# Coefficient rows of an expert pair: one indirect DMA issued by GpSimd in place of two broadcast DMAs issued by SP

## The chip, the cores and the metric

The kernel runs on one NeuronCore of a Trainium2 chip. The metric is the device time of one execution in microseconds. The core has five engines with queues of their own: TensorE (PE in the rows; PEld is its weight load), VectorE (DVE), ScalarE (ACT), GpSimd (POOL) and SyncE (SP, which here only issues DMAs). They wait for each other through semaphores.

## What is computed

The input is 16 x 256 = 4096 tokens of 128 values, float32. They are normalised by layer norm, and then two branches are computed and multiplied. One is a spectral filter with an error-correcting code (it is done before the stage that matters here). The other is a mixture of experts, cut to what matters:

```
coef = zeros((T, 64)).at[arange(T)[:, None], topk_idx].add(topk_w)   # 8 of 64 experts per token
g = einsum('th,ehi->tei', x, Wg)
u = einsum('th,ehi->tei', x, Wu)
h = silu(g) * u * coef[:, :, None]
moe_out = einsum('tei,eih->th', h, Wd)
shared = silu(x @ SWg) * (x @ SWu) @ SWd
return (moe_out + shared).reshape(orig_shape)
```

The output is x + s * silu(moe_out + shared), where s is the result of the first branch. T is 4096, there are 64 experts with 64 hidden values each, and the shared expert has 128.

## The kernel before

**Start.** Rows are loaded, normalised, transposed and split in a high and a low part (fp32 products are made of three fp32r matmuls). The router's scores, the choice of experts and the filter follow. The coefficients are transposed to one row per expert and written to a DRAM tensor `coef_by_expert` of 64 x 4096 (lines 320 to 326, issued by SP). On the way the kernel counts which experts any token uses (lines 478 to 496 on TensorE, 970 to 982 on VectorE): `nact` is their number, and `order` is one row that lists them. Both are written on VectorE, and `order_ready` tells the others. Only the experts in use are computed, two at a time.

**The stage with the experts.** A pair of experts fills the 128 partitions: 64 hidden values of the one, 64 of the other. The tokens are worked in two halves of 2048, each half in four blocks of 512 (`HB` is 4). For each half, pair 0 is the shared expert; then come the pairs of listed experts, pair 1, 2 and so on. Pair and block give the number n = 4k + b. For each n:

- TensorE makes gate and up (`gate_up`, lines 549 to 556; six matmuls), ScalarE silu of the gate (`silu`, line 769: sg), VectorE the product with up from PSUM (`times_up`, line 1006: mt).
- GpSimd multiplies mt with the coefficient row of the token block (`weigh`, line 1185: ht). Pair 0 takes a tile of ones instead.
- ScalarE rounds ht to its high part (`high`, line 764: hh), VectorE subtracts to get the low part (`low`, line 993: hl), and TensorE multiplies with Wd and adds in PSUM (`down`, three matmuls), three blocks later.

The orders are written out by hand. VectorE's order in a pair is mt(0), hl(3 of the pair before), mt(1), hl(0), mt(2), hl(1), w_l of the next pair, mt(3), hl(2) (`pair`, lines 1009 to 1015). ScalarE's is alike with sg and hh, and w_h after hh(1). mt, ht and gu_ps have two buffers each by the parity of b. Weights of the next pair go through one buffer, `raw`: SP loads it once w_l of the pair before is done (`load_next`, line 378), ScalarE makes w_h (line 754), VectorE w_l (line 987), and TensorE's next pair waits for w_l (line 589).

**The coefficient rows.** `cb` are two buffers of 128 x 2048, used in turn. For each pair SP issues two DMAs (`load_coefs`, line 347), each of which reads one row of 2048 coefficients and writes it to 64 partitions. It issues them behind the weights of the same pair, and waits for `h_ready`, that is for GpSimd's multiplies of the pair before the last (line 380). In the first half it also waits until all coefficients are in DRAM (line 372). GpSimd waits for `cb_in0` or `cb_in1` ahead of the first multiply of a pair (lines 1198 and 1203). SP also loads weights and rows for one pair beyond the last of each half, which nobody uses.

**Loops.** `later_pairs` (line 291) is a loop with four pairs written out in it, each in a nested condition; the number of pairs is read into a register by each engine (`value_load` of nact).

Of the kernel before, what the change touches and what calls it, by code (L numbers as in the profile page):

```python
# [5 lines left out]
ALU = mybir.AluOpType  # L6
# [45 lines left out]
def recurrent_block_kernel(nc, x, const, w_el, wle_pad, bel_col, router_t, e_bias, wgu, wd, shared, out):  # L52
# [18 lines left out]
    with ExitStack() as ctx:  # L71
# [3 lines left out]
        def sem(name):  # L75
            return ctx.enter_context(nc.semaphore(name))
# [88 lines left out]
        place = sb("place", [NE, NE])  # L165
        order = sb("order", [1, NE + 4 * UN * PAIR], I32)
# [98 lines left out]
        order_ready = sem("order_ready")  # L265
        sw_h_ready = sem("sw_h_ready")
# [20 lines left out]
        def pairs(n_active):  # L287

            return (n_active + 1) // 2
# [19 lines left out]
        def _(sp):  # L309
# [18 lines left out]
            n_pairs = pairs(sp.value_load(nact[0:1, 0:1], min_val=1, max_val=NE))  # L328
# [16 lines left out]
            def load_coefs(h, chosen, b):  # L345
                for m, e in enumerate(chosen):
                    sp.dma_start(cb[b][m * DI:(m + 1) * DI, :],
                                 coef_dram[bass.ds(e, 1), h * HALF:(h + 1) * HALF].to_broadcast([DI, HALF])
                                 ).then_inc(H[h][f"cb_in{b}"], 16)

# [6 lines left out]
            for h in range(2):  # L357
# [7 lines left out]
                if h == 1:  # L365

                    sp.wait_ge(o["h_ready"], (n_pairs + 1) * HB)
                    sp.wait_ge(o["cb_in0"], (n_pairs + 2) // 2 * 32)
                    sp.wait_ge(o["cb_in1"], (n_pairs + 1) // 2 * 32)
                if h == 0:  # L370
                    for c in range(NCH):
                        sp.wait_ge(coeft_out[c], 32)
                load_coefs(h, chosen, 0)

                def load_next(k, b):

                    chosen = experts(k + 1)
                    sp.wait_ge(s["w_l_ready"], k)
                    load_weights(h, chosen)
                    sp.wait_ge(s["h_ready"], k * HB)  # L380
                    load_coefs(h, chosen, b)

                load_next(1, 1)
                if h == 1:
                    store_results(0)
                later_pairs(sp, n_pairs, lambda k, i, u: load_next(k, u % 2))
# [6 lines left out]
        def _(pe):  # L393
# [99 lines left out]
            def list_experts():  # L493
                pe.wait_ge(place_ready, 1)
                pe.matmul(listing[0:1, 64:64 + NE], cst[0:NE, C_EIDX:C_EIDX + 1], place[:, :],
# [108 lines left out]
            n_pairs = pairs(pe.value_load(nact[0:1, 0:1], min_val=1, max_val=NE))  # L604
# [27 lines left out]
        def _(act):  # L632
# [167 lines left out]
            n_pairs = pairs(act.value_load(nact[0:1, 0:1], min_val=1, max_val=NE))  # L800
# [481 lines left out]
```

## Time and profile before

| | us |
|---|---|
| median of 3 runs | 447.26 |
| lowest and highest | 446.82, 447.95 |
| profiled execution, its own time | 447.76 |
| span from first to last instruction in it | 445.9 |
| first multiply with coefficient rows starts at | 113.68 |

The profile is of one execution. Its span is 1.86 us shorter than that execution's own time, which also has what lies around the first and the last instruction. A row of the timeline has the start and the length in us, the engine, the line, the operation with its output and inputs, the sizes, how many instructions are merged (x2), and in brackets the idle time of the engine before it with what ended it. SPq is SP's queue: the time of a DMA row there is the time of its issue, not of its transfer. In the waits, "POOL ht L1185 <- DVE mt L1006" is time in which GpSimd stood idle ahead of line 1185 until VectorE's line 1006 was done. A VectorE instruction may begin, by the rows, shortly before the one before it ends, as they are pipelined.

### The profile page before, as it was taken

The numbers are of one execution on the slowest core, as the hardware profiler recorded it, in microseconds if no ns is written. First come the engines' busy times: TensorE is split into PE (matmuls) and PEld (weight loads), VectorE is DVE, ScalarE is ACT, GpSimd is POOL, SyncE is SP. The second block draws the span as 40 slices with busy tenths as digits, with TensorE's granted clock in tenths as the row PEclk, the third lists the DMA queues.
The fourth block names the chain that finished last, engine by engine and source line by source line (L and its number), as shares of the span: only waits on it lengthen the run. The fifth ranks groups of instructions, "written<-read, shape, count | busy, mean of one in ns | idle before, by whom it ended". The sixth has DMA issues, their size and how long they took to land.

```text
span 445.9 us, 7120 instructions
## 1 busy us (share of the span) xinstructions
PE 373.5 (84%) x1571; PEld 293.7 (66%) x1572; DVE 329.4 (74%) x700; ACT 230.9 (52%) x426; POOL 245.6 (55%) x194
## 2 busy tenths in 40 slices
PE   0690748678999999999999998899999999999994
PEld 0680746456777767776777776677767777677772
DVE  5995399936677776767777778867777776777777
ACT  1670453525465655556555555555565555555562
POOL 1330556205566666676666754566766667566661
PEclk9995557969899999999999999999999999999999
DMA  8000000224656655576556655666765567655662
GB/s 253 17 0 0 2 1 1 48 49 100 133 130 159 148 116 126 135 158 139 118 123 155 152 124 112 147 183 131 167 140 119 124 146 154 129 121 132 157 149 94
DMA packets 36611, 51.20 MB, mean 115 GB/s; under 512 B 22896, under 2 KB 29680, under 8 KB 31984
## 3 DMA queue, kind: packets, MB, share of 16 engines
q1 hardware_dynamic: 36592, 50.99, 49.5%
q8 instruction: 6, 0.10, 0.1%
q14 instruction: 13, 0.11, 0.1%
HBM read 47.83 MB, written 3.15 MB: 114 GB/s over the span
## 4 chain that ended last, share of the span: by engine, by line
PE 31%; DVE 24%; issue 16%; POOL 15%; ACT 8%; DMA 3%; SPq 1%; DVEq 1%; ACTq 0%; POOLq 0%
POOL ht L1185 14%; PE gu_ps L397 9%; PE gu_ps L399 7%; PE gu_ps L398 7%; DVE mt L1006 6%; ACT hh_all L764 5%; DVE w_l L987 4%; PE y_ps L397 2%; PE y_ps L399 2%; PE y_ps L398 2%; DVE hl_all L993 2%; DMA cb<-coef_by_expert 2%; DVE taken L951 1%; DMA x_sb<-in_x 1%; DVE xn L1020 1%
## 5 line engine op out<-in xcount | busy, mean ns | idle before, releaser
L1185 POOL TENSOR_TENSOR ht<-mt,cb 128x512 f32<-128x512 f32 x136 | 201.5, 1486 | 111.8 <-DVE mt L1006 109.5
L993 DVE TENSOR_TENSOR hl_all<-ht,hh_all 128x512 fp32r<-128x512 f32 x144 | 135.9, 943 | 49.0 <-ACT hh_all L764 49.0
L764 ACT ACTIVATE hh_all<-ht 128x512 fp32r<-128x512 f32 x144 | 90.6, 629 | 76.7 <-POOL ht L1185 76.7
L397 PE MATMUL gu_ps<-xh,w_l 128*128 128x512 f32 x272 | 111.6, 410 | 21.5 <-DVE w_l L987 21.5
L1006 DVE TENSOR_TENSOR mt<-gu_ps,sg 128x512 f32<-128x512 f32 x144 | 98.6, 685 | 38.8 <-PE gu_ps L399 38.6
L769 ACT ACTIVATE sg<-gu_ps 128x512 f32<-128x512 f32 x144 | 85.6, 594 | 70.7 <-PE gu_ps L399 66.2
L399 PE MATMUL gu_ps<-xh,w_h 128*128 128x512 f32 x272 | 107.5, 395 | 0.0
L398 PE MATMUL gu_ps<-xl,w_h 128*128 128x512 f32 x272 | 107.3, 395 | 0.0
L397 PEld LDWEIGHTS gu_ps<-xh,w_l 128*128 128x128 f32 x272 | 51.3, 189 | 46.5 <-issue 31.6
L399 PEld LDWEIGHTS gu_ps<-xh,w_h 128*128 128x128 f32 x272 | 51.4, 189 | 12.4
L398 PEld LDWEIGHTS gu_ps<-xl,w_h 128*128 128x128 f32 x272 | 51.5, 189 | 10.7
L397 PE MATMUL y_ps<-hh_all,w_l 128*128 128x512 f32 x136 | 54.1, 397 | 0.9 <-DVE hl_all L993 0.9
L398 PE MATMUL y_ps<-hl_all,w_h 128*128 128x512 f32 x136 | 53.7, 395 | 0.0
L399 PE MATMUL y_ps<-hh_all,w_h 128*128 128x512 f32 x136 | 53.7, 395 | 0.0
L397 PEld LDWEIGHTS y_ps<-hh_all,w_l 128*128 128x128 f32 x136 | 25.6, 188 | 7.5 <-DVE hl_all L993 2.0
L399 PEld LDWEIGHTS y_ps<-hh_all,w_h 128*128 128x128 f32 x136 | 25.6, 188 | 6.0
L398 PEld LDWEIGHTS y_ps<-hl_all,w_h 128*128 128x128 f32 x136 | 25.6, 188 | 5.7
L1185 POOL TENSOR_TENSOR ht<-mt,ones 128x512 f32<-128x512 f32 x8 | 11.8, 1481 | 31.1 <-DVE mt L1006 31.0
L397 PE MATMUL y_ps<-rt_h,xl 128*128 128x64 f32 x32 | 12.9, 402 | 15.7 <-POOL xl L1097 15.7
L987 DVE TENSOR_TENSOR w_l<-raw,w_h 128x384 fp32r<-128x384 f32 x36 | 21.7, 602 | 0.5 <-ACT w_h L754 0.5
L397 PEld LDWEIGHTS y_ps<-rt_h,xl 128*128 128x128 f32 x32 | 10.6, 330 | 16.4 <-POOL xl L1097 16.4
L754 ACT ACTIVATE w_h<-raw 128x384 fp32r<-128x384 f32 x36 | 18.4, 510 | 1.0 <-DMA raw<-in_wd 1.0
(186 smaller groups left out, 355.8 us busy)
## 6 DMA issues: line engine op xcount, KB each, us to landing
cb<-coef_by_expert SPq DMA_DIRECT2D x72, 512.0 KB, 5.7
raw<-in_wgu SPq DMA_DIRECT2D x72, 64.0 KB, 2.2
raw<-in_wd SPq DMA_DIRECT2D x72, 32.0 KB, 2.1
x_sb<-in_x SPq DMA_DIRECT2D x8, 256.0 KB, 5.5
out_y<-xn SPq DMA_DIRECT2D x8, 256.0 KB, 4.4
coef_by_expert<-sfc SPq DMA_DIRECT2D x8, 128.0 KB, 2.6
cst<-in_const SPq DMA_DIRECT2D x1, 360.0 KB, 7.2
wle_sb<-in_wle_pad SPq DMA_DIRECT2D x1, 256.0 KB, 4.4
```

The source lines that it names most:

```text
L397: pe.matmul(out_ap, ll, rh, start=start, stop=False, skip_group_check=True)
L398: pe.matmul(out_ap, lh, rl, start=False, stop=False, skip_group_check=True)
L399: return pe.matmul(out_ap, lh, rh, start=False, stop=True, skip_group_check=True)
L754: act.activation(w_h[b][:, :], raw[:, :], ACT.Copy).then_inc(s["w_h_ready"], 1)
L764: act.activation(hh[b], ht[b % 2][:, :], ACT.Copy).then_inc(s["hh_ready"], 1)
L769: act.activation(sg[b % 2][:, :], gu_ps[:, 2 * (b % 2), :], ACT.Silu).then_inc(s["silu_ready"], 1)
L951: last = dve.match_replace(taken[:, t, :], etop[:, t, :], masked[:, t, :], -BIG)
L987: dve.tensor_tensor(w_l[b][:, :], raw[:, :], w_h[b][:, :].bitcast(F32), ALU.subtract)\
L993: dve.tensor_tensor(hl[b], ht[b % 2][:, :], hh[b].bitcast(F32), ALU.subtract)\
L1006: dve.tensor_tensor(mt[b % 2][:, :], gu_ps[:, 2 * (b % 2) + 1, :], sg[b % 2][:, :], ALU.mult)\
L1020: dve.tensor_tensor(gt[:, g, :], gt[:, g, :], s_t[:, blocks_of(h, g)], ALU.mult)\
L1185: pool.tensor_tensor(ht[b % 2][:, :], mt[b % 2][:, :], by, ALU.mult).then_inc(s["h_ready"], 1)
```

## The change

SP no longer fetches coefficient rows. `coef_by_expert` is viewed as 128 rows of 2048, row 2e + h for expert e and half h. VectorE writes a table `cb_row` of 128 x 64 integers: column h * 32 + k - 1 holds, in partition p, the row for pair k in half h, that of the first expert in partitions 0 to 63 and of the second in 64 to 127. For that TensorE's listing matmul now gives the list on all 128 partitions. GpSimd issues one indirect DMA per pair: each partition of `cb` gets the row that its number in the column names. Where they stand in GpSimd's order: in the first half the one for pair 1 behind all multiplies of pair 0, in the second half behind the second multiply of pair 0; the one for pair k from 2 on ahead of the multiplies of pair k - 1, and from k = 3 on behind a wait for the last multiply of pair k - 2. GpSimd's loops become nested conditions over all 32 possible pairs, with the last pair behind them. `nact` now holds the number of experts beyond the first, from which the same number of pairs follows. No row is fetched for a pair beyond the last.

```diff
--- before.py
+++ after.py
@@ -163,6 +163,7 @@
         act_c = sb("act_c", [NE, 1])
         rk = sb("rk", [NE, 3])
         place = sb("place", [NE, NE])
+        cb_row = sb("cb_row", [P, 2 * NPAIR], I32)
         order = sb("order", [1, NE + 4 * UN * PAIR], I32)
         nact = sb("nact", [1, 1], I32)
 
@@ -263,6 +264,7 @@
         place_ready = sem("place_ready")
         order_ps_ready = sem("order_ps_ready")
         order_ready = sem("order_ready")
+        rows_ready = sem("rows_ready")
         sw_h_ready = sem("sw_h_ready")
         sw_l_ready = sem("sw_l_ready")
 
@@ -284,9 +286,9 @@
         def blocks_of(h, b):
             return slice(h * HALF + b * BLK, h * HALF + (b + 1) * BLK)
 
-        def pairs(n_active):
-
-            return (n_active + 1) // 2
+        def pairs(beyond_first):
+
+            return beyond_first // 2 + 1
 
         def later_pairs(eng, n_pairs, body):
 
@@ -325,7 +327,7 @@
                                  coef_t[a * NE:(a + 1) * NE, c, :].rearrange("e (t p) -> e t p", p=P)
                                  ).then_inc(coeft_out[c], 16)
             sp.wait_ge(order_ready, 2)
-            n_pairs = pairs(sp.value_load(nact[0:1, 0:1], min_val=1, max_val=NE))
+            n_pairs = pairs(sp.value_load(nact[0:1, 0:1], min_val=0, max_val=NE - 1))
 
             def experts(k):
 
@@ -342,12 +344,6 @@
                     sp.dma_start(raw[m * DI:(m + 1) * DI, 2 * D:3 * D],
                                  wd[pick].rearrange("a i h -> (a i) h")).then_inc(s["raw_in"], 16)
 
-            def load_coefs(h, chosen, b):
-                for m, e in enumerate(chosen):
-                    sp.dma_start(cb[b][m * DI:(m + 1) * DI, :],
-                                 coef_dram[bass.ds(e, 1), h * HALF:(h + 1) * HALF].to_broadcast([DI, HALF])
-                                 ).then_inc(H[h][f"cb_in{b}"], 16)
-
             def store_results(h):
                 for g in range(HB):
                     sp.wait_ge(H[h]["res_ready"], g + 1)
@@ -362,28 +358,17 @@
                     o = H[0]
                     sp.wait_ge(o["w_l_ready"], n_pairs + 1)
                 load_weights(h, chosen)
-                if h == 1:
-
-                    sp.wait_ge(o["h_ready"], (n_pairs + 1) * HB)
-                    sp.wait_ge(o["cb_in0"], (n_pairs + 2) // 2 * 32)
-                    sp.wait_ge(o["cb_in1"], (n_pairs + 1) // 2 * 32)
-                if h == 0:
-                    for c in range(NCH):
-                        sp.wait_ge(coeft_out[c], 32)
-                load_coefs(h, chosen, 0)
-
-                def load_next(k, b):
+
+                def load_next(k):
 
                     chosen = experts(k + 1)
                     sp.wait_ge(s["w_l_ready"], k)
                     load_weights(h, chosen)
-                    sp.wait_ge(s["h_ready"], k * HB)
-                    load_coefs(h, chosen, b)
-
-                load_next(1, 1)
+
+                load_next(1)
                 if h == 1:
                     store_results(0)
-                later_pairs(sp, n_pairs, lambda k, i, u: load_next(k, u % 2))
+                later_pairs(sp, n_pairs, lambda k, i, u: load_next(k))
             store_results(1)
             for h in range(2):
                 sp.wait_ge(H[h]["res_out"], 16 * HB)
@@ -492,7 +477,7 @@
 
             def list_experts():
                 pe.wait_ge(place_ready, 1)
-                pe.matmul(listing[0:1, 64:64 + NE], cst[0:NE, C_EIDX:C_EIDX + 1], place[:, :],
+                pe.matmul(listing[:, 64:64 + NE], cst[0:NE, C_EIDX:C_EIDX + 1].to_broadcast([NE, P]), place[:, :],
                           start=True, stop=True).then_inc(order_ps_ready, 1)
 
 
@@ -601,7 +586,7 @@
             gate_up(0, 2, 2, S)
             gate_up(0, 3, 3, S)
             down(0, 0, 0, S, True)
-            n_pairs = pairs(pe.value_load(nact[0:1, 0:1], min_val=1, max_val=NE))
+            n_pairs = pairs(pe.value_load(nact[0:1, 0:1], min_val=0, max_val=NE - 1))
             rest_of_half(0)
 
             last_n = n_pairs * HB
@@ -797,7 +782,7 @@
             silu(0, 3, 3)
             high(0, 2, 2)
             act.wait_ge(order_ready, 2)
-            n_pairs = pairs(act.value_load(nact[0:1, 0:1], min_val=1, max_val=NE))
+            n_pairs = pairs(act.value_load(nact[0:1, 0:1], min_val=0, max_val=NE - 1))
             last_n = n_pairs * HB
             rest_of_half(0)
 
@@ -970,7 +955,7 @@
             dve.wait_ge(used_ps_ready, 1)
             dve.tensor_scalar(act_c[:, :], listing[0:NE, 0:1], 0.0, None, ALU.is_gt).then_inc(active_ready, 1)
             dve.wait_ge(rank_ps_ready, 1)
-            dve.tensor_copy(nact[:, :], listing[0:1, 10:11]).then_inc(order_ready, 1)
+            dve.tensor_scalar(nact[:, :], listing[0:1, 10:11], -1.0, 0.0, ALU.add, ALU.max).then_inc(order_ready, 1)
 
 
             then(dve.tensor_scalar(rk[:, 0:1], listing[0:NE, 9:10], listing[0:NE, 8:9], None, ALU.subtract))
@@ -980,6 +965,13 @@
                .then_inc(place_ready, 1)
             dve.wait_ge(order_ps_ready, 1)
             dve.tensor_copy(order[0:1, 0:NE], listing[0:1, 64:64 + NE]).then_inc(order_ready, 1)
+            for m in range(PAIR):
+                mine = slice(m * DI, (m + 1) * DI)
+                chosen = listing[mine, 64:64 + NE].rearrange("p (k m) -> p m k", m=PAIR)[:, m, :]
+                for h in range(2):
+                    last = dve.tensor_scalar(cb_row[mine, h * NPAIR:(h + 1) * NPAIR], chosen, 2.0, float(h),
+                                             ALU.mult, ALU.add)
+            last.then_inc(rows_ready, 1)
 
             def split_low(h, k, b):
                 s = H[h]
@@ -1041,7 +1033,7 @@
             times_up(0, 3, 3)
             low(0, 2, 2)
             dve.wait_ge(order_ready, 2)
-            n_pairs = pairs(dve.value_load(nact[0:1, 0:1], min_val=1, max_val=NE))
+            n_pairs = pairs(dve.value_load(nact[0:1, 0:1], min_val=0, max_val=NE - 1))
             last_n = n_pairs * HB
             rest_of_half(0)
 
@@ -1188,22 +1180,48 @@
                 for b in range(HB):
                     weigh(h, k * HB + b, b, b_cb)
 
+            coef_halves = coef_dram.rearrange("e (h t) -> (e h) t", h=2)
+
+            def load_coefs(h, k):
+                b = (k - 1) % 2
+                pool.indirect_dma_start(
+                    cb[b][:, :], None, coef_halves,
+                    bass.IndirectOffsetOnAxis(cb_row[:, h * NPAIR + k - 1:h * NPAIR + k], 0)
+                ).then_inc(H[h][f"cb_in{b}"], 16)
+
+            def guarded(h, k):
+
+                s = H[h]
+                with pool.If(k <= n_pairs):
+                    if k >= 3:
+                        pool.wait_ge(s["h_ready"], (k - 1) * HB)
+                    load_coefs(h, k)
+                    b = (k - 2) % 2
+                    pool.wait_ge(s[f"cb_in{b}"], ((k - 2) // 2 + 1) * 16)
+                    pair(h, k - 1, b)
+                    if k < NPAIR:
+                        guarded(h, k + 1)
+
             for h in range(2):
                 s = H[h]
-                pair(h, 0, None)
+                for b in range(HB):
+                    weigh(h, b, b, None)
+                    if h == 1 and b == 1:
+                        load_coefs(h, 1)
                 if h == 0:
                     pool.wait_ge(order_ready, 2)
-                    n_pairs = pairs(pool.value_load(nact[0:1, 0:1], min_val=1, max_val=NE))
+                    n_pairs = pairs(pool.value_load(nact[0:1, 0:1], min_val=0, max_val=NE - 1))
                     last_n = n_pairs * HB
-                pool.wait_ge(s["cb_in0"], 32)
-                pair(h, 1, 0)
-
-                def one(k, i, u):
-                    b_cb = 1 - u % 2
-                    pool.wait_ge(s[f"cb_in{b_cb}"], i * (16 * UN) + 32 * (u // 2 + u % 2 + 1))
-                    pair(h, k, b_cb)
-
-                later_pairs(pool, n_pairs, one)
+                    pool.wait_ge(rows_ready, 1)
+                    for c in range(NCH):
+                        pool.wait_ge(coeft_out[c], 32)
+                    load_coefs(h, 1)
+                guarded(h, 2)
+                for odd in range(2):
+                    with pool.If(n_pairs % 2 == odd):
+                        b = 1 - odd
+                        pool.wait_ge(s[f"cb_in{b}"], n_pairs * 8 + 8 * odd)
+                        pair(h, n_pairs, b)
```

## Rows read from the trace of the kernel before

**Rows 1.** The head of the page

```profile
span 445.9 us, 7120 instructions
```

**Rows 2.** The waits of the core: who waited for whom, us, times, longest

```profile
POOL ht L1185 <- DVE mt L1006: 140.5, 108, 21.7
...
PE gu_ps L397 <- DVE w_l L987: 21.5, 34, 1.9
...
POOL ht L1185 <- DMA cb<-coef_by_expert: 2.3, 1, 2.3
...
ACT w_h L754 <- DMA raw<-in_wd: 1.0, 1, 1.0
```

**Rows 3.** DMA issues of the page: KB each, median us to landing

```profile
cb<-coef_by_expert SPq DMA_DIRECT2D x72, 512.0 KB, 5.7
```

**Rows 4.** Timeline of one pair in the steady state: start, us, engine, line, operation

```profile
203.13 1.67 POOL L1185 TENSOR_TENSOR ht<-mt,cb 128x512 f32<-128x512 f32 x1 [1.70 <-DVE mt L1006]
...
204.90 0.63 ACT L764 ACTIVATE hh_all<-ht 128x512 fp32r<-128x512 f32 x1 [0.72 <-POOL ht L1185]
...
205.11 1.29 POOL L1185 TENSOR_TENSOR ht<-mt,cb 128x512 f32<-128x512 f32 x1 [0.30 <-DVE mt L1006]
...
205.54 1.12 SPq L347 DMA_DIRECT2D cb<-coef_by_expert  x2
205.57 1.39 DVE L993 TENSOR_TENSOR hl_all<-ht,hh_all 128x512 fp32r<-128x512 f32 x1 [0.53 <-ACT hh_all L764]
...
206.88 0.68 DVE L1006 TENSOR_TENSOR mt<-gu_ps,sg 128x512 f32<-128x512 f32 x1
...
207.48 0.68 DVE L993 TENSOR_TENSOR hl_all<-ht,hh_all 128x512 fp32r<-128x512 f32 x1
...
207.63 2.97 POOL L1185 TENSOR_TENSOR ht<-mt,cb 128x512 f32<-128x512 f32 x2 [1.23 <-DVE mt L1006]
...
210.07 1.08 DVE L993 TENSOR_TENSOR hl_all<-ht,hh_all 128x512 fp32r<-128x512 f32 x1 [0.85 <-ACT hh_all L764]
...
211.08 0.54 DVE L987 TENSOR_TENSOR w_l<-raw,w_h 128x384 fp32r<-128x384 f32 x1
...
211.75 0.50 PE L397 MATMUL gu_ps<-xh,w_l 128*128 128x512 f32 x1 [0.55 <-DVE w_l L987]
...
212.30 1.67 POOL L1185 TENSOR_TENSOR ht<-mt,cb 128x512 f32<-128x512 f32 x1 [1.70 <-DVE mt L1006]
```

**Rows 5.** Timeline of VectorE before the first half

```profile
100.65 0.21 DVE L982 CAST order<-y_ps 1x64 int32<-1x64 f32 x1 [0.58 <-PE y_ps L495]
102.31 0.69 DVE L1006 TENSOR_TENSOR mt<-gu_ps,sg 128x512 f32<-128x512 f32 x1 [1.45 <-PE gu_ps L399]
```

**Rows 6.** Timeline of SP, first coefficient rows

```profile
106.11 1.14 SPq L347 DMA_DIRECT2D cb<-coef_by_expert  x2
```

**Rows 7.** Groups of instructions of GpSimd, with the idle time before them

```profile
L1116 POOL PARTITION_ALL_REDUCE mmr<-mm x1 | 0.4, 372 | 5.6 <-issue 5.6
...
L1128 POOL TENSOR_SCALAR dimc<-dimc 128x1 f32<-128x1 f32 x1 | 0.3, 280 | 8.1 <-ACT dimc L696 8.1
```

**Rows 8.** Timeline of VectorE and GpSimd in the second pair

```profile
117.93 1.60 POOL L1185 TENSOR_TENSOR ht<-mt,cb 128x512 f32<-128x512 f32 x1 [1.29 <-DVE mt L1006]
...
118.31 1.64 DVE L987 TENSOR_TENSOR w_l<-raw,w_h 128x384 fp32r<-128x384 f32 x1
```

**Rows 9.** Chain of waits at the first coefficient rows

```profile
106.77 6.84 DMA cb<-coef_by_expert
```

**Rows 10.** Timeline of GpSimd at the start of the first half

```profile
109.78 1.60 POOL L1185 TENSOR_TENSOR ht<-mt,ones 128x512 f32<-128x512 f32 x1 [1.16 <-DVE mt L1006]
113.68 1.29 POOL L1185 TENSOR_TENSOR ht<-mt,cb 128x512 f32<-128x512 f32 x1 [2.31 <-DMA cb<-coef_by_expert]
115.35 1.29 POOL L1185 TENSOR_TENSOR ht<-mt,cb 128x512 f32<-128x512 f32 x1 [0.38 <-DVE mt L1006]
```

**Rows 11.** Timeline of GpSimd at the change of halves

```profile
277.47 1.58 POOL L1185 TENSOR_TENSOR ht<-mt,ones 128x512 f32<-128x512 f32 x1 [3.15 <-DVE mt L1006]
```

## The prediction

> **What bounds the kernel now.** I read the page first, then the waits summed by pair, then the timeline of one pair, then the starts of both halves. The span is 445.9 us [rows 1]. In the waits the reader is to see a ring: GpSimd waits for VectorE (140.5 us), TensorE waits 34 times, once a pair, for w_l of VectorE (21.5 us), and the coefficient rows are waited for once, 2.3 us; ScalarE waits once, 1.0 us, for weights [rows 2]. So what is removed is paid for nowhere but once. The 72 transfers of cb are 36 loads of two [rows 3], one per half for a pair beyond the last, so each half has 17 pairs.
>
> In one pair [rows 4], ht (the multiply on GpSimd) of block 3 begins at 203.13 and again at 212.30: a pair takes 9.17 us. I number the four blocks 0 to 3; primed ones are of the next pair. ht(3) ends at 204.80 (203.13 + 1.67). ScalarE's hh(3) runs from 204.90 to 205.53, VectorE's hl(3) could begin at 205.57, yet takes 1.39 where hl(0') takes 0.68: it ends 0.56 after ht(0') does (206.40). mt(1') ends 0.60 later, at 207.56. ht(1') then takes 1.68 instead of 1.29, since hl(0') began just before it: the two hts from 207.63 take 2.97, and the first ends 1.14 to 1.15 after hl(0') does (208.16). hl(1') is held by ht(2') in the same way and ends 0.55 after it, at 211.15; w_l follows within 0.47 (211.62) and TensorE starts the next pair at 211.75, having idled 0.55. Two readings follow. **Two-input operations of VectorE and GpSimd exclude each other**, and **GpSimd's two long waits per pair (0.30 before ht(0'), then 1.23 before ht(1')) lie inside a ring that it helps to set**. Its idle time is thus no free room of 1.5 us.
>
> **The change part by part.**
>
> *What leaves SP.* 72 issues and the waits ahead of them. SP issues weights in 9.17 us periods and ScalarE waited 1.0 us once for them [rows 2]. Worth 0; the cover is the time between landing and use, and nothing is late next.
>
> *VectorE's four small conversions.* One of a 64-column row takes 0.21, four 0.84, in the 1.45 us that VectorE idles before its first mt [rows 5]. Cost 0. The listing matmul has as many columns as before: 0.
>
> *The transfer on GpSimd, between pairs.* Load k+1 stands ahead of pair k's ht(0), behind a wait for pair k-1's last ht (0.10, as from ht end to hh start [rows 4]). Call X the time for which the issue keeps GpSimd's four multiplies from running. No row shows an indirect transfer. Lower end: near nothing, 0.2, if the issue only passes through the queue, like SP's rows, which keep no arithmetic back. SP's issue of the two transfers takes 1.14 [rows 6] (1.12 in the steady state [rows 4]). Upper end for each time: twice that, 2.3. A far upper row is the one special operation, 5.6 us of idle before it [rows 7]; it stands beside a load of its code and I keep it for a rival. I take SP's 1.12 for the same megabyte, plus 0.28, what GpSimd takes over one 128x1 column [rows 7], since it has to read the column of row numbers: **X = 1.40**. By the Trainium skill, "DMA: Bandwidth & Descriptors", section "Latency and other measured facts", the software path needs about 1 us to its first byte; X = 1.0 would give, by the next paragraph, an estimate of 463 us.
>
> Now the ring with X in it, by ends of operations [rows 4, 8]. From the end of ht(3): 0.10, X, ht(0') 1.29, ht(1') 1.29 directly behind (hl(3) went first while the issue ran, so mt(1') is ready); hl(0') ends 0.55 later, mt(2') 0.60, hl(1') 0.60; ht(2'), which waits for that hl, ends 1.14 later; w_l, held by it, 0.42 later (in the first half's start w_l takes 1.64 and ends at 119.95, ht at 119.53 [rows 8]); mt(3') 0.60, hl(2') 0.60, ht(3') 1.14. Sum **8.33 + X** against 9.17 now. But ht(0') cannot start before hl(3) lets it: hl(3), unhindered, ends 206.25, so ht(0') ends 207.39 at the earliest, which acts as X = 1.20. So the added time per insertion is X - 0.20 up to X = 0.56 or so, a flat 0.36 to X = 1.20, and X - 0.84 beyond. At 1.40: 0.56.
>
> How many: loads 2 to 17 of each half stand between pairs, 32, less the one in the first half that is hidden by the wait of the next paragraph: 31. The last pair has none ahead of it. **31 x 0.56 = 17.4 us**; bounds 0 (X = 0.2) and 31 x 1.46 = 45.3 (X = 2.3).
>
> *The first load.* Now SP issues it at 106.11 and it has landed at 106.77 + 6.84 = 113.61, 7.50 after the issue began [rows 6, 9]. The new one stands behind the four multiplies of pair 0, the last of which ends at 109.78 + 1.60 = 111.38 [rows 10]. Issue 111.48, landing 7.50 + 1.40 - 1.12 = 7.78 later at 119.26; the multiply that began at 113.68 begins at 119.33, 5.65 late. The next one no longer idles 0.38 [rows 10]. **+5.3 us.** Bounds: 4.1 with X = 0.2, 6.2 with X = 2.3. What is behind: hl, mt, w_l and TensorE, all of which have run out of earlier work by then. In the second half load 1 is issued behind ht(1), ahead of a multiply that idles 3.15 us for VectorE [rows 11], and has over 9 us until use: 0.
>
> *GpSimd's other work.* Nested conditions in place of loops: the tests run while the last ht is busy (1.67), cost 0; if a far jump took more, 0.30 us of idle lies behind it [rows 4] and then twice the excess, about 2 us.
>
> *Sum.* 17.4 + 5.3 = 22.7. The profiled execution took 447.76, which becomes 470.5; the median of the runs, 447.26, is 0.5 below it and becomes **470.0**.
>
> **The rivals.**
>
> *A, the issue keeps the multiplies back hardly at all (X up to 0.2).* For: GpSimd's sequencer only hands it on, as SP does. Against: SP has no arithmetic to show it on, and someone must make 128 row addresses. Only the first load costs: 447.3 + 4.1 = 451.4.
>
> *B, the issue holds the port too, or is long.* Then hl(3) stays behind both the issue and ht(0'), and mt(1') behind hl(3). By the same rows: 0.10 + X + 1.29 + 0.55 + 0.60, then hl(0') 0.60, ht(1') 1.14, ht(2') 1.29, hl(1') 0.55, w_l 0.47, mt(3') 0.60, hl(2') 0.60, ht(3') 1.14 = 8.93 + X, so 1.16 per insertion at 1.40: 31 x 1.16 + 5.3 = 41.3, 488.6 us. For: VectorE and GpSimd exclude each other in every pair [rows 4]. Against: the issue multiplies nothing. The Trainium skill, "SBUF — State Buffer", section "SBUF: two separate sides", says that the ports which the two share are locked for a whole instruction, and that GpSimd cannot write descriptors while VectorE holds both. By that rule the issue would be held by VectorE rather than hold it, which rival B's price leaves out. A long issue without the port (X = 2.0) gives 447.3 + 31 x 1.16 + 5.9 = 489.
>
> *C, faster.* The issue puts hl(3) ahead of ht(0'), so hl(3) takes 0.68 and not 1.39: the inversion that now costs 0.7 us is gone. If then w_l, which follows hl(1') without a gap, keeps ahead of ht(2'), the ring is 0.10 + X + 1.29 + 1.29 + 0.55 + 0.60 + 0.60 + 0.47 (w_l), then ht(2') 1.14 and ht(3') 1.29: 7.33 + X = 8.73 at X = 1.40, 0.44 less than now: -13.6 + 5.3, 439.0 us. It decides by who gets the port between hl(1') and w_l, and it ends above X = 1.67. For: ht(2') would be ready only just before that moment. Against: the one place where this happens today went the other way, w_l 1.64 [rows 8].
>
> *D, it moves code.* The first use of a special operation had 5.6 us of idle before it [rows 7]; once, that gives 475.6, and lies in the range. In every pair it would give over 600; nothing speaks for it but the lack of a row.
>
> **How the numbers follow.** No change can be told within about 0.3% of this kernel (1.3 us, by runs from 446.82 to 447.95). My forecast with X from 0.56 to 1.9 has 0.60: it runs from 463 (flat part: 31 x 0.36 + 4.4 on top) to 486. A has 0.08, B 0.16, D 0.03, C 0.09; 0.04 is for small effects that cancel (a smaller X with the load landing sooner, 446 to 448.6). Faster by over 0.3% is C and little else, 0.10; same 0.04; slower 0.86. The range takes in A's 451.4 and B up to X = 2.15 without the port: 451 to 495. Only C, the same and the tail of B are outside, about 2 in 10.
>
> **What would show it.** In the waits: GpSimd waits some 8 us once for the rows of the first pair instead of 2.3. In the timeline: a gap of about 1.5 us between ht(3) and ht(0'); hl(3) back at 0.68; ht(0') and ht(1') back to back; w_l at 1.1 to 1.6, held by ht(2'); a pair every 9.73 us, and TensorE's wait for w_l grown from 0.55 to about 1.1 per pair. A period of 9.17 speaks for A, 10.3 with hl(3) still long for B, 8.7 for C. The forecast is wrong if X is far from 1.4, if the transfer lands more than a period after its issue (then GpSimd waits for cb in every pair), or if TensorE's granted clock falls with the longer gaps.

## The result and the profile after

The changed kernel takes 478.98 us (median of 4 runs, 478.72 to 479.85) against 447.29: ratio 1.0711, 95% interval 1.0691 to 1.0730, 31.7 us slower. The forecast was 470.0 in a range of 451 to 495. Of the runs below, two (469.5 us in e6, 448.0 in e11) lay over 1.5% above the fastest run of their kernel and are left out.

From the page of the changed kernel: the span, three groups of instructions (line, engine, operation, count, busy time and mean ns, then the idle time before them), and the issues of the indirect DMA with the median time to landing.

```profile
span 476.9 us, 6795 instructions
...
L1177 POOL TENSOR_TENSOR ht<-mt,cb 128x512 f32<-128x512 f32 x136 | 196.2, 1451 | 109.2 <-DVE mt L998 105.1
L985 DVE TENSOR_TENSOR hl_all<-ht,hh_all 128x512 fp32r<-128x512 f32 x144 | 160.6, 1115 | 62.3 <-ACT hh_all L749 62.3
...
L1187 POOL DMA_INDIRECT cb<-coef_by_expert,cb_row x34 | 33.5, 986 | 8.9 <-DVE mt L998 6.5
...
cb<-coef_by_expert,cb_row POOLq DMA_INDIRECT x34, 5.4
```

Beside [rows 1, 3], the span is 31.0 us longer, GpSimd's 34 issues take 0.99 us each, and VectorE's hl operations, of which nothing was changed, now take 1115 ns each; the page of before had 943. The rows land 5.4 us after the issue. The waits, as in [rows 2]:

```profile
POOL ht L1177 <- DVE mt L998: 134.4, 80, 21.4
...
PE gu_ps L382 <- DVE w_l L979: 49.1, 34, 1.9
...
POOL ht L1177 <- DMA cb<-coef_by_expert,cb_row: 3.5, 1, 3.5
...
ACT w_h L739 <- DMA raw<-in_wd: 1.2, 1, 1.2
```

TensorE still waits for w_l once per pair, but for 49.1 us in all instead of 21.5. GpSimd waits for coefficient rows once, as before. ScalarE's wait for weights is as it was. Now one pair, from the timeline, as in [rows 4]:

```profile
223.32 1.31 POOL L1177 TENSOR_TENSOR ht<-mt,cb 128x512 f32<-128x512 f32 x1 [2.07 <-DVE mt L998]
...
224.27 0.69 DVE L998 TENSOR_TENSOR mt<-gu_ps,sg 128x512 f32<-128x512 f32 x1 [0.81 <-PE gu_ps L384]
...
224.90 0.96 POOL L1187 DMA_INDIRECT cb<-coef_by_expert,cb_row  x1 [0.27 <-POOL ht L1177]
...
225.38 2.36 DVE L985 TENSOR_TENSOR hl_all<-ht,hh_all 128x512 fp32r<-128x512 f32 x1 [0.42 <-ACT hh_all L749]
...
225.88 1.30 POOL L1177 TENSOR_TENSOR ht<-mt,cb 128x512 f32<-128x512 f32 x1
...
227.67 0.68 DVE L998 TENSOR_TENSOR mt<-gu_ps,sg 128x512 f32<-128x512 f32 x1
...
228.27 0.68 DVE L985 TENSOR_TENSOR hl_all<-ht,hh_all 128x512 fp32r<-128x512 f32 x1
...
228.49 2.86 POOL L1177 TENSOR_TENSOR ht<-mt,cb 128x512 f32<-128x512 f32 x2 [1.30 <-DVE mt L998]
...
230.86 1.04 DVE L985 TENSOR_TENSOR hl_all<-ht,hh_all 128x512 fp32r<-128x512 f32 x1 [1.31 <-ACT hh_all L749]
...
231.82 0.55 DVE L979 TENSOR_TENSOR w_l<-raw,w_h 128x384 fp32r<-128x384 f32 x1
...
233.11 1.61 POOL L1177 TENSOR_TENSOR ht<-mt,cb 128x512 f32<-128x512 f32 x1 [1.76 <-DVE mt L998]
```

The ht(3) at 223.32 ends at 224.63. The issue begins 0.27 later and takes 0.96. The reader is to see hl(3): it begins at 225.38, takes 2.36 us where it took 1.39 in [rows 4], and ends at 227.74, 0.56 after ht(0') (227.18). It stood behind the issue and behind the multiply. mt(1') and the next multiplies follow as before, 1.0 us later. A pair takes 10.09 us (one issue to the next, 224.90 to 234.99 in the list of issues) instead of 9.17.

One pair of the first half is different; it stands here with the pair after it, which is of the common kind:

```profile
144.36 0.69 DVE L998 TENSOR_TENSOR mt<-gu_ps,sg 128x512 f32<-128x512 f32 x1 [1.07 <-PE gu_ps L384]
...
144.72 0.96 POOL L1187 DMA_INDIRECT cb<-coef_by_expert,cb_row  x1 [0.27 <-POOL ht L1177]
...
145.21 0.69 DVE L985 TENSOR_TENSOR hl_all<-ht,hh_all 128x512 fp32r<-128x512 f32 x1 [0.15 <-ACT hh_all L749]
...
145.70 2.60 POOL L1177 TENSOR_TENSOR ht<-mt,cb 128x512 f32<-128x512 f32 x2
...
153.51 0.69 DVE L998 TENSOR_TENSOR mt<-gu_ps,sg 128x512 f32<-128x512 f32 x1 [0.69 <-PE gu_ps L384]
...
154.25 0.97 POOL L1187 DMA_INDIRECT cb<-coef_by_expert,cb_row  x1 [0.27 <-DVE mt L998]
...
154.74 2.36 DVE L985 TENSOR_TENSOR hl_all<-ht,hh_all 128x512 fp32r<-128x512 f32 x1 [0.53 <-ACT hh_all L749]
```

In the first of them mt(0') is late: it ends at 144.36 + 0.69 = 145.05, only 0.16 before hl(3) begins at 145.21, in the middle of the issue, and hl(3) takes 0.69. In the second mt(0') ends at 154.20, 0.54 before hl(3), which again comes 0.49 us into the issue, and hl(3) takes 2.36. That pair of 9.53 us (154.25 - 144.72) is the one that the flat part of my sum describes. From this came **theory 1: the issue itself leaves the shared port free; a multiply whose mt is done takes it while it still stands behind the issue, long before it can run. Theory 2 (rival B of the prediction): the issue holds the port.**

The start of the first half, GpSimd alone, as in [rows 10]:

```profile
107.53 1.60 POOL L1177 TENSOR_TENSOR ht<-mt,ones 128x512 f32<-128x512 f32 x1 [1.16 <-DVE mt L998]
109.31 1.30 POOL L1187 DMA_INDIRECT cb<-coef_by_expert,cb_row  x1 [0.19 <-issue]
110.91 0.96 POOL L1187 DMA_INDIRECT cb<-coef_by_expert,cb_row  x1 [0.30 <-DVE hl_all L985]
115.32 2.50 POOL L1177 TENSOR_TENSOR ht<-mt,cb 128x512 f32<-128x512 f32 x2 [3.45 <-DMA cb<-coef_by_expert,cb_row]
```

The first fetch lands 5.9 us after its issue (109.31 to about 115.2), and the multiply with the first rows begins 7.79 us after the one at 107.53, where it was 3.90 [rows 10]: 3.9 us late.

**Two measures.** What lies ahead of the experts' stage varies from run to run whatever the kernel: VectorE's first mt began at 100.1 to 105.5 us in the fourteen profiles of the table. In the five in which it began after 104.4 TensorE's granted clock between 92 and 100 us was 0.50, the lower of its two levels (1.2 of 2.4 GHz); in the others it was 0.69 to 0.89 on the mean. So beside the times I give the *stage*, from the start of the first mt to the start of the last w_l (before: 102.31 to 434.65, 332.3 us), and the time per *pair*, from the end of one w_l to the end of the next in the steady part. Each ratio is to runs of the kernel before that were made beside it.

| kernel | time, us | ratio, interval | stage | pair |
|---|---|---|---|---|
| before | 447.3 | 1 | 332.3 | 9.17 |
| changed | 479.0 | 1.071 (1.069 to 1.073) | 365.5 | 10.09 |
| e1 loops alone | 450.1 | 1.006 (1.003 to 1.008) | 333.4 | 9.22 |
| e2 hl(3) first | 475.3 | 1.062 (1.057 to 1.067) | 360.2 | 9.88 |
| e3 issue behind ht(0) | 459.3 | 1.026 (1.022 to 1.031) | 344.3 | 9.22 |
| e4 256-byte rows | 481.3 | 1.072 (1.063 to 1.080) | 362.8 | 10.09 |
| e5 two issues | 504.6 | 1.132 (1.127 to 1.137) | 388.6 | 10.72 |
| e6 e3, second issue late | 462.5 | 1.032 (1.027 to 1.037) | 345.2 | 9.22 |
| e7 first fetch early | 476.1 | 1.065 (1.062 to 1.067) | 359.9 | 10.09 |
| e8 e3 and e7 | 455.2 | 1.021 (1.017 to 1.025) | 339.2 | 9.22 |
| e9 before, one wait | 438.1 | 0.978 (0.973 to 0.983) | 321.9 | 8.78 |
| e10 e8, one wait | 474.7 | 1.057 (1.052 to 1.062) | 359.5 | 9.97 |
| e11 changed, one wait | 442.1 | 0.985 (0.980 to 0.990) | 327.0 | 8.78 |
| e12 e7, one wait | 438.7 | 0.979 (0.974 to 0.983) | 321.5 | 8.78 |

The changed stage is 33.2 us longer than before. From the first w_l to the second 10.92 became 14.31, to the third 9.19 became 10.90: 5.1 us. The second of these spans has an insertion in it; in e7 below, where the first rows come early, it is 10.10, 0.9 more than before. So 4.2 us are left for the start, and the 31 insertions have the other 29.0, or 0.93 each. Spans without an issue in them take 9.16 and 9.23.

### The profile page after: what moved, and what is told of

Read it like the earlier page. It is cut to its first block, busy times and chain, and to the rows that moved or that the text cites. A ratio compares the mean times of both kernels' runs of the same rounds, so it can differ in the third digit from the quotient of the medians.

```text
span 476.9 us, 6795 instructions
## 1 busy us (share of the span) xinstructions
PE 375.7 (79%) x1571; PEld 295.0 (62%) x1572; DVE 352.7 (74%) x704; ACT 228.2 (48%) x426; POOL 273.8 (57%) x228
## 4 chain that ended last, share of the span: by engine, by line
PE 32%; DVE 23%; issue 21%; POOL 12%; ACT 7%; DMA 1%; SPq 1%; DVEq 1%; POOLq 0%; ACTq 0%
POOL ht L1177 11%; PE gu_ps L382 9%; PE gu_ps L384 7%; PE gu_ps L383 7%; DVE mt L998 5%; DVE w_l L979 5%; ACT hh_all L749 4%; PE y_ps L382 3%; PE y_ps L383 2%; PE y_ps L384 2%; DVE hl_all L985 2%; DVE taken L936 1%; DVE xn L1012 1%; DVE wsel L940 1%; DVE gtaken L925 1%
## 5 line engine op out<-in xcount | busy, mean ns | idle before, releaser
L1177 POOL TENSOR_TENSOR ht<-mt,cb 128x512 f32<-128x512 f32 x136 | 196.2, 1451 | 109.2 <-DVE mt L998 105.1
L985 DVE TENSOR_TENSOR hl_all<-ht,hh_all 128x512 fp32r<-128x512 f32 x144 | 160.6, 1115 | 62.3 <-ACT hh_all L749 62.3
L382 PE MATMUL gu_ps<-xh,w_l 128*128 128x512 f32 x272 | 112.4, 413 | 49.1 <-DVE w_l L979 49.1
L384 PE MATMUL gu_ps<-xh,w_h 128*128 128x512 f32 x272 | 108.7, 400 | 0.0
L1187 POOL DMA_INDIRECT cb<-coef_by_expert,cb_row x34 | 33.5, 986 | 8.9 <-DVE mt L998 6.5
L979 DVE TENSOR_TENSOR w_l<-raw,w_h 128x384 fp32r<-128x384 f32 x36 | 23.6, 656 | 0.7 <-ACT w_h L739 0.7
```

Of the source, the lines that this page charges most:

```text
L382: pe.matmul(out_ap, ll, rh, start=start, stop=False, skip_group_check=True)
L384: return pe.matmul(out_ap, lh, rh, start=False, stop=True, skip_group_check=True)
L979: dve.tensor_tensor(w_l[b][:, :], raw[:, :], w_h[b][:, :].bitcast(F32), ALU.subtract)\
L985: dve.tensor_tensor(hl[b], ht[b % 2][:, :], hh[b].bitcast(F32), ALU.subtract)\
L1177: pool.tensor_tensor(ht[b % 2][:, :], mt[b % 2][:, :], by, ALU.mult).then_inc(s["h_ready"], 1)
L1187: pool.indirect_dma_start(cb[b][:, :], None, coef_halves, bass.IndirectOffsetOnAxis(cb_row[:, h * NPAIR + k - 1:h * NPAIR + k], 0)).then_i ...
```

## The experiments

**e1, the loops alone.** In the kernel before, the first pair's lines and GpSimd's `later_pairs` become `guarded(h, 1)`, with

```diff
+            def guarded(h, k):
+                with pool.If(k <= n_pairs):
+                    b = (k - 1) % 2
+                    pool.wait_ge(H[h][f"cb_in{b}"], ((k - 1) // 2 + 1) * 32)
+                    pair(h, k, b)
+                    if k < NPAIR:
+                        guarded(h, k + 1)
```

> The kernel before with one part of the change alone: GpSimd's loops become nested conditions over 32 pairs, and SP still fetches the rows. My theory: branches and straight code cost nothing, the tests run while the last ht is busy; 447.3 us, 9.17 us per pair. Rival: the nested code (far jumps, fetches of code) costs part of the 31 us; then some us above 447.3 and gaps ahead of ht(0').

450.1 us, 9.22 per pair: the rival has a small part of it, 0.6%. The two rows:

```profile
207.02 0.69 DVE L1006 TENSOR_TENSOR mt<-gu_ps,sg 128x512 f32<-128x512 f32 x1 [0.69 <-PE gu_ps L399]
...
207.88 1.29 POOL L1185 TENSOR_TENSOR ht<-mt,cb 128x512 f32<-128x512 f32 x1 [0.40 <-DVE mt L1006]
```

ht(0') begins 0.17 us after its mt ends (207.71). In [rows 4] ht(1') followed its mt by 0.07 (207.56 to 207.63), and in this kernel the multiplies after the first follow by 0.14. So each multiply goes out some 0.07 later, hl(3) is held as much longer (1.48 instead of 1.39), and a pair takes 0.05 to 0.06 more. These 0.06 are part of the 0.93 per insertion above. The far jump at the end of a half shows nowhere. Whether the straight code or its waits on constants make the 0.07 is open.

**e2, hl(3) ahead of ht(0').**

```diff
 def weigh(h, n, b, b_cb):
...
+                if b == 0 and b_cb is not None:
+                    pool.wait_ge(s["hl_ready"], n)
                 pool.wait_ge(s["m_ready"], n + 1)
```

> The changed kernel, with ht(0') also waiting for hl(3) of the pair before. Theory 1, the queued ht(0') takes the port as soon as its mt is there, while the issue leaves the port free: hl(3) falls from 2.36 to 0.68 us and the ring is 0.10 + 0.63 + 0.04 + 0.68 + 0.07 + 1.29 = 2.81 up to the end of ht(0'), then 6.94: 9.75 per pair instead of 10.09, 479.0 - 31 x 0.34 = 468.4 us, although a wait was added. Theory 2, the issue itself holds the port: hl(3) begins only when the issue ends, 0.27 + 0.97 + 0.68 + 0.07 + 1.29 = 3.28, 10.22 per pair, 483 us.

```profile
204.36 0.69 DVE L998 TENSOR_TENSOR mt<-gu_ps,sg 128x512 f32<-128x512 f32 x1 [0.69 <-PE gu_ps L384]
...
205.09 0.96 POOL L1189 DMA_INDIRECT cb<-coef_by_expert,cb_row  x1 [0.27 <-POOL ht L1179]
...
205.58 0.69 DVE L985 TENSOR_TENSOR hl_all<-ht,hh_all 128x512 fp32r<-128x512 f32 x1 [0.53 <-ACT hh_all L749]
...
206.50 2.54 POOL L1179 TENSOR_TENSOR ht<-mt,cb 128x512 f32<-128x512 f32 x2 [0.45 <-DVE hl_all L985]
```

hl(3) runs within the issue (205.58, the issue lasting from 205.09 to 206.05) and takes 0.69, although mt(0') was done at 205.05, 0.53 before it. Only ht(0') is kept from standing ready behind it. An issue that held the port could not give this row: **theory 2 falls**. A wait more made the kernel 3.7 us faster. The size was off: 9.88 per pair and not 9.75, as ht(0') starts 0.23 after hl(3) ends (206.27) and not 0.07. The pairs without an issue take 9.9 too, so here the wait sets the pair, and the issue is hidden beside it.

**e3, the issue behind ht(0).** In `guarded` the issue and its wait stand behind the pair's first multiply.

```diff
-                    load_coefs(h, k)
                     b = (k - 2) % 2
                     pool.wait_ge(s[f"cb_in{b}"], ((k - 2) // 2 + 1) * 16)
-                    pair(h, k - 1, b)
+                    weigh(h, (k - 1) * HB, 0, b)
+                    if k >= 3:
+                        pool.wait_ge(s["h_ready"], (k - 1) * HB)
+                    load_coefs(h, k)
+                    for m in range(1, HB):
+                        weigh(h, (k - 1) * HB + m, m, b)
```

> The changed kernel with the issue moved behind ht(0) of the pair, into the 1.23 us that GpSimd idles there. Both theories of the port: the issue (0.97) ends before mt(1') is ready, 9.2 to 9.3 per pair, about 479.0 - 31 x 0.85 = 452.6 us. Rival, the cost is GpSimd's time or the software transfers as such, wherever they stand: stays within 5 us of 479.

The pair is as expected, 9.22, the same as e1 with no issue on GpSimd at all: placed here the issue costs nothing per pair. The time is 6.7 us above what I had written. The start is 6.6 us longer than in the kernel before (15.33 and 11.37 for 10.92 and 9.19), and in each half one pair takes 10.7 to 10.8. The common pair, and then two others of the first half, from its start and the long one:

```profile
203.73 1.46 DVE L985 TENSOR_TENSOR hl_all<-ht,hh_all 128x512 fp32r<-128x512 f32 x1 [0.55 <-ACT hh_all L749]
...
204.78 1.25 POOL L1187 DMA_INDIRECT cb<-coef_by_expert,cb_row  x1
...
205.11 0.68 DVE L998 TENSOR_TENSOR mt<-gu_ps,sg 128x512 f32<-128x512 f32 x1
...
205.71 0.68 DVE L985 TENSOR_TENSOR hl_all<-ht,hh_all 128x512 fp32r<-128x512 f32 x1
```

```profile
128.38 0.69 DVE L998 TENSOR_TENSOR mt<-gu_ps,sg 128x512 f32<-128x512 f32 x1 [0.85 <-PE gu_ps L384]
...
128.84 0.98 POOL L1187 DMA_INDIRECT cb<-coef_by_expert,cb_row  x1
129.44 2.25 DVE L985 TENSOR_TENSOR hl_all<-ht,hh_all 128x512 fp32r<-128x512 f32 x1 [0.37 <-ACT hh_all L749]
...
147.65 0.69 DVE L998 TENSOR_TENSOR mt<-gu_ps,sg 128x512 f32<-128x512 f32 x1 [0.15 <-PE gu_ps L384]
...
148.79 0.97 POOL L1187 DMA_INDIRECT cb<-coef_by_expert,cb_row  x1
...
149.40 2.25 DVE L985 TENSOR_TENSOR hl_all<-ht,hh_all 128x512 fp32r<-128x512 f32 x1 [1.06 <-ACT hh_all L749]
```

In the common pair mt(1') ends at 205.79, after hl(0') has begun (205.71), and hl(0') takes 0.68. In the long one mt(1') ends at 148.34, ht(1') stands ready, and hl(0') takes 2.25. At the start mt(1') ends at 129.07, 0.23 after the issue has begun and 0.37 before hl(0'), and hl(0') takes 2.25. It is theory 1 again at another place.

The rows also say when. What counts is how long mt has been done when hl begins, not whether it was done when the issue began. Over all kernels here but e2 and e5, hl begins within an issue 289 times. In 128 of them mt had been done for 0.37 us or more, and hl took 2.21 to 2.38. In 158 it had been done for at most 0.16 or was not done yet, and hl took 0.67 to 0.69. The three others (0.23 to 0.52) are first fetches, behind which no multiply could run, as its rows were not there; hl took 0.69. In e2 and e5, where a wait or a second issue stands between, hl took 0.68 or 0.69 in all 59 cases, with mt done up to 0.56 before.

**e4, rows of 256 bytes.** All but 64 coefficients of each partition are zeros here, so that most tokens' shares are left out of the output. The 64 that come are not the right ones either, as the numbers in `cb_row` now count rows of 64.

```diff
+            pool.memset(cb[0][:, :], 0.0)
+            pool.memset(cb[1][:, :], 0.0)
...
-                    cb[b][:, :], None, coef_halves,
+                    cb[b][:, 0:64], None, coef_dram.rearrange("e (r w) -> (e r) w", w=64),
```

> The changed kernel, but each indirect DMA brings 64 values per partition (256 bytes) and not 2048 (8192 bytes); the other coefficients are zeros, so the results leave them out. My theory: an issue costs by its 128 rows, not by bytes; DMA_INDIRECT stays at 0.97, the pair at 10.09, and only the first wait for rows (3.5 us) shrinks to 1 or less: 476 us. Rival, the issue's time goes by bytes or descriptors: DMA_INDIRECT falls under 0.7 and the pair under 9.9; below 472 us. Rival, 1 MB of traffic per pair delays other work: a shorter pair with the same issue.

The issue stays at 0.99 us and the pair at 10.09, while the transfer lands in 2.8 us instead of 5.4. So neither bytes nor traffic take part in the pair. The stage is 2.7 us shorter, by the first wait. The time is not; in the profiled execution the first mt began 4.4 us later than in the changed kernel's (104.48 and 100.06).

**e5, a second issue behind the first** (64 bytes per partition to a spare tile).

```diff
                     load_coefs(h, k)
+                    pool.indirect_dma_start(
+                        spare[:, (h * NPAIR + k - 1) * 16:(h * NPAIR + k) * 16], None, coef_dram.rearrange("e (r w) -> (e r) w", w=16),
+                        bass.IndirectOffsetOnAxis(cb_row[:, h * NPAIR + k - 1:h * NPAIR + k], 0)
+                    ).then_inc(spare_in, 16)
```

> The changed kernel with a second indirect DMA (64 bytes per partition, into a spare tile, waited for by nobody) right behind the one for pairs 2 and up: the suspected cost is doubled. The ring 9.10 + X (8.93 + 0.17 for the wait + X) with X = 2 x 0.97 gives 11.04 per pair: 479.0 + 31 x 0.97 = 509 us. Rival, a second issue overlaps the first: under 490 us.

504.6 us and 10.72 per pair, 0.63 more for a second issue that mostly takes 0.97 and begins 0.30 after the first ends. GpSimd's time is charged, but hl(3) is now free (0.68 to 0.69), as no multiply stands directly behind the first issue, which gives part of it back. My sum had left that out.

**e6, a second issue behind ht(2)**, in e3. There w_l runs and ht(3) is not yet ready.

```diff
                     for m in range(1, HB):
                         weigh(h, (k - 1) * HB + m, m, b)
+                        if m == 2:
+                            pool.indirect_dma_start(
+                                spare[:, (h * NPAIR + k - 1) * 16:(h * NPAIR + k) * 16], None, coef_dram.rearrange("e (r w) -> (e r) w", w=16),
+                                bass.IndirectOffsetOnAxis(cb_row[:, h * NPAIR + k - 1:h * NPAIR + k], 0)
+                            ).then_inc(spare_in, 16)
```

> The kernel of e3 (issue behind ht(0)) with a second indirect DMA (64 bytes per partition, into a spare tile) behind ht(2), where GpSimd idles 1.7 us, VectorE's w_l runs at that moment and ht(3) is not ready yet. Theory 1 (only a queued ht takes the port, the issue leaves it free): w_l stays at 0.55, the pair as in e3, the time within 1.5 us of e3. Theory 2 (the issue holds the port): w_l is held for 0.6 to 0.8 us and stands in the ring: 0.6 us more per pair, 18 us above e3.

```profile
204.78 1.27 POOL L1207 DMA_INDIRECT spare<-coef_by_expert,cb_row  x1
...
205.11 0.55 DVE L981 TENSOR_TENSOR w_l<-raw,w_h 128x384 fp32r<-128x384 f32 x1
```

w_l begins 0.33 us into the issue and takes 0.55. The pair stays at 9.22 and the stage is 0.9 us longer than e3's, with one irregular pair more. The times differ by 3.2 us, more than the 1.5 expected but far from the 18 of theory 2; in the profiles the first mt began 3.8 us later than in e3's. Again theory 1, by w_l.

**e7, the first fetch early** (ahead of the first half's pair 0), and **e8**, with e3's place.

```diff
+            pool.wait_ge(rows_ready, 1)
+            for c in range(NCH):
+                pool.wait_ge(coeft_out[c], 32)
+            load_coefs(0, 1)
             for h in range(2):
                 s = H[h]
...
-                    pool.wait_ge(rows_ready, 1)
-                    for c in range(NCH):
-                        pool.wait_ge(coeft_out[c], 32)
-                    load_coefs(h, 1)
```

> The changed kernel with the first half's first fetch ahead of pair 0's multiplies, where GpSimd idles, instead of behind them. My theory: the rows land by about 108, the first wait of 3.5 us is gone, and nothing else changes: 479.0 less 3.5 to 5.5, so 473.5 to 475.5 us. Rival, the wait was covered by TensorE's other work: within 1 us of 479.

> e3 and e7 together: the issue behind ht(0), the first fetch early. If the two costs are separate, they add: e3 less 3.5 to 5.5 us. If e3 comes out at 452.6, this is 447 to 449, no different from the kernel before or up to 2 us faster, since the kernel before waits 2.3 us for its first rows too.

e7: 476.1 us, 2.9 less, the stage 5.6 less: the first two spans between w_l are 10.04 and 10.10 instead of 14.31 and 10.90, 5.1 of the 5.6, so the start's cost is shown to be the late first fetch. e8: 455.2 and not 447 to 449. The two savings add (e3 less 4.0), but e3 itself had been misjudged. Of the 6.9 us by which e8's stage is longer than before's, three irregular pairs (10.70, 10.75 and 10.72) have 4.6 and the 0.06 of each other pair most of the rest.

**e9 to e12, one wait ahead of ht(2').** If the order at the port sets the ring, rival C's order can be forced: hl(1') first, and w_l, which follows it without a gap, keeps ahead of the multiply.

```diff
+                if b == 2:
+                    pool.wait_ge(s["hl_ready"], n)
                 pool.wait_ge(s["m_ready"], n + 1)
```

e9 puts it in the kernel before, e10 in e8, e11 in the changed kernel, e12 in e7.

> The kernel before with one wait more: ht(2') waits for hl(1'), so that w_l, which follows hl(1') at once, gets the port before ht(2'). The same ring with a queued multiply taking the port gives 8.85 per pair instead of 9.17: 447.0 - 34 x 0.3 = 436 to 437 us. If the order at the port is not what sets the ring, a wait more can only hold: 447 or more (9.2 per pair or more).

> e8 (issue behind ht(0), first fetch early) with the same wait ahead of ht(2'). Theory 1 says that the two collide: hl(1') goes earlier, ht(1') then stands ready and queued behind the issue, takes the port before hl(0'), and the ring grows to 9.95 per pair: e8 455.2 + 31 x 0.7 = 477 us. Without theory 1 (an issue is harmless in a gap, whatever is queued behind it) it gains as e9 does: 445 us.

> The changed kernel with the wait ahead of ht(2') alone, the issue where the change has it. The ring by theory 1: 8.85 per pair, since mt(0') now comes after the issue has begun, nothing is queued behind the issue, and hl(3) goes first: 479.0 - 31 x 1.24 = 440.6 us, faster than the kernel before, with the issue (0.97) in full. Rival: the issue's time on GpSimd is the cost itself; then the gain is at most e9's 10 us: 469.

> e11 with the first fetch ahead of pair 0's multiplies as in e7 (mt to w_l 5.6 us shorter there): 440.6 - 5 = 435.6 us, level with e9 or up to 2 us under it, since e9 still waits 2.3 us for its first rows.

438.1, 474.7, 442.1 and 438.7 us, each within 3.1 us of what was expected, with 8.78, 9.97, 8.78 and 8.78 per pair. Timelines of e10 and then of e11:

```profile
203.26 0.68 DVE L998 TENSOR_TENSOR mt<-gu_ps,sg 128x512 f32<-128x512 f32 x1
...
204.64 0.97 POOL L1189 DMA_INDIRECT cb<-coef_by_expert,cb_row  x1
...
205.25 2.24 DVE L985 TENSOR_TENSOR hl_all<-ht,hh_all 128x512 fp32r<-128x512 f32 x1 [1.31 <-ACT hh_all L749]
```

```profile
201.23 0.68 DVE L985 TENSOR_TENSOR hl_all<-ht,hh_all 128x512 fp32r<-128x512 f32 x1
...
201.83 0.55 DVE L979 TENSOR_TENSOR w_l<-raw,w_h 128x384 fp32r<-128x384 f32 x1
...
202.04 2.73 POOL L1179 TENSOR_TENSOR ht<-mt,cb 128x512 f32<-128x512 f32 x2 [1.88 <-DVE hl_all L985]
...
205.04 1.13 POOL L1189 DMA_INDIRECT cb<-coef_by_expert,cb_row  x1 [0.27 <-POOL ht L1179]
...
205.24 0.68 DVE L998 TENSOR_TENSOR mt<-gu_ps,sg 128x512 f32<-128x512 f32 x1
...
205.84 0.68 DVE L985 TENSOR_TENSOR hl_all<-ht,hh_all 128x512 fp32r<-128x512 f32 x1
...
206.19 2.74 POOL L1179 TENSOR_TENSOR ht<-mt,cb 128x512 f32<-128x512 f32 x2
```

In e10, the place that was free in e3 has become a bad one: mt(1') is done at 203.94, 1.31 before hl(0'), and hl(0') takes 2.24. Beside e9, the same issue costs 1.19 us per pair here. In e11, w_l begins at 201.83, before the multiply that waited for hl(1') (202.04) can take the port, and is 0.55 long. At the issue (205.04 to 206.17) mt(0') ends only at 205.92, after hl(3) has begun, so nothing is ready behind it and hl(3) passes in 0.68. The issue is no shorter than in the changed kernel, 1.12 us on the mean, and the pair is 8.78, as without it in e9. e11 is the changed kernel with two lines more, and it is faster than the kernel before. e9 and e12, both 2.2% under it, cannot be told apart.

## Why the forecast held, and which of its steps did not

- **The bound** held: a ring (a closed chain of waits, once round per pair) through GpSimd's and VectorE's turns at a port, in which idle time of GpSimd is no free room. Its sums, extended by theory 1, gave the last four kernels beforehand.
- **The order at the port was the step that failed.** I took it that hl(3) "went first while the issue ran", and wrote 8.33 + X. This held in 1 of 31 insertions, the pair of 9.53 us above, which is the flat part of my sum (9.17 + 0.36). In two (issues at 123.71 and 297.26) hl(3) came only after the issue. In the other 28 hl(3) took 2.35 to 2.38 and stayed behind, as rival B had it, to which I gave 0.16; B's 8.93 + X, with 0.97 and 0.27 for the 0.10 of the wait, makes 10.07, measured 10.09. Two of my signs failed with it: hl(3) is not back at 0.68, and w_l, which I had expected at 1.1 to 1.6, takes 0.55. But B's reason, that the issue holds the port, was wrong as well: e2, e6 and the pair at 144.72 have VectorE pass within the issue.
- **X** was taken too long, 1.40 for 0.97. With X = 0.97 my ring gives 463 and B's 475, or 480 with the longer wait. The forecast of 470 lay between through two errors that partly cancel, which is luck: the term 31 x 0.56 = 17.4 us, measured 29.0.
- **Beside rival B** stood that VectorE would hold up the issue. It is seen at a small size: the issues that begin while hl or w_l runs (nearly all issues of e3, e6, e8, e11 and e12) take what is left of that operation and 0.82 to 0.87 us more, 0.97 to 1.43 in all. In e3 hl(3) ends at 205.19, 0.41 after the issue began at 204.78, and the issue takes 1.25. Those that begin while neither runs take 0.95 to 0.98, but for the first and for the first of the second half, which begins beside another operation of VectorE (xn). The Trainium skill, "SBUF — State Buffer", section "SBUF: two separate sides", has the shared ports locked by whoever starts first, for the whole instruction. The traces agree for hl against ht (in [rows 4] hl(3), which takes 0.68 alone, ends 0.56 after ht(0') does); that a multiply can take the lock while the issue ahead of it still runs is what e2 adds.
- **The start**: +5.3, measured 4.2, and otherwise composed. The landing took 5.9 us and not 7.78, the multiply was 3.9 late and not 5.65, and GpSimd waited 3.5 us once for rows and not some 8. Of the 1.7 us by which the next span grew, 0.9 are the insertion in it. Beside the other 0.8, TensorE's granted clock was 0.63 between 120 and 124 us, after a stretch (116 to 120) in which it was busy for 1.28 of 4 us; that the clock caused them is not shown.
- **Costs set to 0**: SP's removed issues, yes. The four conversions, yes (0.17 to 0.20 each, 0.93 us of idle still behind them). The nested conditions, no: 0.05 to 0.06 per pair by e1.
- The rivals: A falls by the 10.09, D by the first issue (1.30 us, with 0.19 idle before it). C fell as a forecast, for nothing gave w_l its turn; e9 and e11 show its mechanism once it is forced.

## What to carry to other kernels

Where two engines take turns at one port, ask at each place not how long the new instruction is, but which instruction stands ready behind it and whom that shuts out: the same 1 us issue cost 0.93 us per pair in the changed kernel, 1.19 in e10 against e9, and nothing in e3 against e1 or in e11 against e9, by what was ready behind it. A wait that only fixes the order (let the short operation on the ring pass first) can gain time by itself: 9.2 us in e9, 36.9 in e11. And an engine's long idle gaps inside a ring are not room; put new work where its successor is not yet ready, and put first fetches as early as their inputs allow.

## What was not expected of the hardware

- A multiply on GpSimd that is ready behind an indirect DMA's issue shuts VectorE's two-input operation out for the rest of the issue and its own 1.30 us (2.21 to 2.38 us in place of 0.68). By the rows it takes the port between 0.16 and 0.37 us after its mt is done. What in GpSimd does this, no run here shows.
- The issue takes 0.97 us for 128 rows, be they 8192, 256 or 64 bytes long. It took longer, 1.24 on the median in e3, where VectorE's hl was running as it began, and 0.96 where hl only came later (e2): it waits for VectorE's operation at its start, but does not hold VectorE up.
- The first indirect DMA of the kernel took 1.30 us; no load of code stood before it in the trace, and why it is longer stays open.
